# Normalising the last pair in units of 512 rows, on ScalarE and VectorE

### Which function is being tuned?

```python
xa = ssp(x)                                  # ssp(v) = softplus(v) - ln 2
g = rbf @ W_k2f
xi = ssp(xa @ W_i + b_i)
xj_feat = ssp(xa @ W_j + b_j)
m = xi + segment_sum(g * xj_feat[idx_j], idx_i)
for l in range(3):
    y = ssp(m)
    m = m + (ssp(y @ W_res1[l] + b_res1[l]) @ W_res2[l] + b_res2[l])
m = ssp(m)
h = u * x + (m @ W_out + b_out)
v = x + h
out = (v - mean(v)) / sqrt(var(v) + 1e-5)    # along the 128 features
```

### What was edited?

The loop over the pairs stays as it is. For the last pair alone VectorE's statistics are signalled in halves of a group; Pool works out variance plus epsilon and its power -0.5 on 4 columns at a time, and nothing else. ScalarE normalises the first group (activation Identity with a scale and a bias per row), VectorE the second. VectorE's instructions are put in a new order, and each half is stored alone, ScalarE's two first.

```diff
@@ -420,10 +430,13 @@
             sp.wait_ge(s_out[0], 16 * i)
             sp.wait_ge(s_out[1], 16 * i)
-            store(i, LAST, 0)
-            store(i, LAST, 1)
-            sp.wait_ge(s_out[0], 16 * PAIRS)
-            sp.wait_ge(s_out[1], 16 * PAIRS)
+            for q in range(2):
+                for h in range(2):
+                    sp.wait_ge(s_ldve if q else s_lact, h + 1)
+                    sp.dma_start(out[LAST + q * GROUP:LAST + (q + 1) * GROUP, :]
+                                 .rearrange("(p j) f -> p j f", j=TILES)[:, 4 * h:4 * h + 4, :],
+                                 z[:, q, 4 * h:4 * h + 4, :]).then_inc(s_lout, 16)
+            sp.wait_ge(s_lout, 4 * 16)
         @block.gpsimd
@@ -556,7 +569,14 @@
                 pair(i)
             pair(PAIRS - 1, last=True)
             for q in range(2):
-                normalise(PAIRS - 1, q)
+                for h in range(2):
+                    half = slice(4 * h, 4 * h + 4)
+                    pool.wait_ge(s_lmv, 2 * q + h + 1)
+                    nc.gpsimd.tensor_tensor(out=veps[:, q, half], in0=mv[:, q, half, 1], in1=eps_row[:, half],
+                                            op=ALU.add).then_inc(s_lve, 1)
+                    pool.wait_ge(s_lve, 2 * q + h + 1)
+                    nc.gpsimd.tensor_tensor(out=rstd[:, q, half], in0=veps[:, q, half], in1=minus_half[:, half],
+                                            op=ALU.pow).then_inc(s_lrs, 1)
         @block.scalar
@@ -736,6 +756,12 @@
                 all_pairs(short=True)
             with act.Else():
                 all_pairs(short=False)
+            for h in range(2):
+                act.wait_ge(s_lsh, h + 1)
+                for j in range(4 * h, 4 * h + 4):
+                    last = nc.scalar.activation(z[:, 0, j, :], z[:, 0, j, :], ACT.Identity, bias=shift[:, 0, j:j + 1],
+                                                scale=rstd[:, 0, j:j + 1])
+                last.then_inc(s_lact, 1)
         @block.vector
@@ -1011,13 +1037,53 @@
                 all_pairs(short=True)
             with dve.Else():
                 all_pairs(short=False)
-            for q in range(2):
-                for h in range(2):
-                    add_x(PAIRS - 1, q, h)
-            for q in range(2):
-                row_stats(PAIRS - 1, q, 0)
-                row_stats(PAIRS - 1, q, 1)
-                mean_variance(PAIRS - 1, q)
+            def last_stats(q, h):
+
+                dve.wait_ge(s_z, 2 * (2 * (PAIRS - 1) + q) + h + 1)
+                for j in range(4 * h, 4 * h + 4):
+                    last = nc.vector.bn_stats(stats[:, q, j, :], z[:, q, j, :])
+                last.then_inc(s_lst, 1)
+
+            def last_mean_variance(q, h):
+
+                dve.wait_ge(s_lst, 2 * q + h + 1)
+                dve.sem_inc(s_dpass, 1)
+                for j in range(4 * h, 4 * h + 4):
+                    last = nc.vector.bn_aggr(mv[:, q, j, :], stats[:, q, j, :])
+                last.then_inc(s_lmv, 1)
+
+            def last_shift(h):
+
+                half = slice(4 * h, 4 * h + 4)
+                dve.wait_ge(s_lrs, h + 1)
+                nc.vector.scalar_tensor_tensor(out=shift[:, 0, half], in0=mv[:, 0, half, 0], scalar=-1.0,
+                                               in1=rstd[:, 0, half], op0=ALU.mult, op1=ALU.mult).then_inc(s_lsh, 1)
+
+            def last_normalise(h):
+
+                dve.wait_ge(s_lrs, 2 + h + 1)
+                dve.sem_inc(s_dpass, 1)
+                for j in range(4 * h, 4 * h + 4):
+                    last = nc.vector.tensor_scalar(z[:, 1, j, :], z[:, 1, j, :], mv[:, 1, j, 0:1], rstd[:, 1, j:j + 1],
+                                                   ALU.subtract, ALU.mult)
+                last.then_inc(s_ldve, 1)
+
+            add_x(PAIRS - 1, 0, 0)
+            add_x(PAIRS - 1, 0, 1)
+            last_stats(0, 0)
+            add_x(PAIRS - 1, 1, 0)
+            last_mean_variance(0, 0)
+            last_stats(0, 1)
+            last_stats(1, 0)
+            last_mean_variance(0, 1)
+            add_x(PAIRS - 1, 1, 1)
+            last_mean_variance(1, 0)
+            last_shift(0)
+            last_stats(1, 1)
+            last_shift(1)
+            last_mean_variance(1, 1)
+            last_normalise(0)
+            last_normalise(1)
         @block.tensor
```

More of the change, by code:

```diff
@@ L252, in gnn_kernel @@
         s_out = [sem("stored_A"), sem("stored_B")]
+        s_lst = sem("last_stats_ready")
+        s_lmv = sem("last_mean_var_ready")
+        s_lve = sem("last_var_eps")
+        s_lrs = sem("last_rstd_ready")
+        s_lsh = sem("last_shift_ready")
+        s_lact = sem("last_normalised_by_scalar")
+        s_ldve = sem("last_normalised_by_vector")
+        s_lout = sem("last_stored")
         block = ctx.enter_context(nc.Block())
```

### Where does the old version spend its time?

One profiled execution on the slowest core, in us unless ns is written; L12 is line 12 of the kernel. 1 busy time (PEld: TensorE's weight loads), 2 busy tenths in 40 slices (PEclk: granted clock), 3 DMA queues, 4 the chain that ended last, 5 costly groups with the idle time before them and its releaser, 6 DMA issues.

```text
span 2248.3 us, 39120 instructions
## 1 busy us (share of the span) xinstructions
PE 2016.7 (90%) x9573; PEld 1263.1 (56%) x9695; DVE 1721.1 (77%) x4310; ACT 1965.3 (87%) x3726; POOL 1710.7 (76%) x1863
## 2 busy tenths in 40 slices
PE   3777999999960499999999999999999999999996
PEld 2767998999960244444444444444444444444443
DVE  2566998999960288888888888888888888888886
ACT  2566998999950499999999999999999999999995
POOL 7772776777756456667988888888888888888886
PEclk8888999999985699999999999999999999999998
DMA  8999998999953222333333334433334334433331
GB/s 305 395 403 376 258 272 230 259 264 262 261 141 27 51 103 103 112 112 129 124 136 144 140 149 149 149 143 121 129 138 149 140 149 149 149 129 128 135 140 66
DMA packets 140329, 388.93 MB, mean 173 GB/s; under 512 B 18619, under 2 KB 52135, under 8 KB 135127
## 3 DMA queue, kind: packets, MB, share of 16 engines
q1 hardware_dynamic: 97079, 319.28, 39.6%
q0 software_dynamic: 34496, 25.72, 8.1%
q10 hardware_dynamic: 8672, 42.93, 4.7%
HBM read 228.70 MB, written 159.15 MB: 173 GB/s over the span
## 4 chain that ended last, share of the span: by engine, by line
ACT 46%; issue 16%; PE 2%; POOL 2%; ACTq 1%; DMA 1%; DVE 0%; POOLq 0%; SPq 0%; DVEq 0%
ACT e L680 27%; ACT t L691 19%; PE ps L1190 1%; POOL z L532 1%; ACTq L678 1%; PE ps L1199 1%; POOL message_sums L478 0%; DMA xi_nat<-atom_layer_results 0%; POOL rstd L521 0%; PE ps L1172 0%; ACTq L695 0%; DMA message_sums<-comb,rows 0%; DMA xj_nat<-message_sums 0%; DVE ug L942 0%; POOL x_ring L495 0%
## 5 line engine op out<-in xcount | busy, mean ns | idle before, releaser
L1190 PE MATMUL ps<-ug,w 128*128 128x512 f32 x2352 | 1145.2, 609 | 16.0 <-DVE ug L942 0.5
L942 DVE SCALAR_TENSOR_TENSOR ug<-t,ps 128x512 f32<-128x512 f32 x1176 | 772.5, 684 | 296.3 <-ACT t L691 281.9
L680 ACT ACTIVATE e<-ps 128x512 f32<-128x512 f32 x1372 | 785.2, 623 | 111.9 <-PE ps L1172 111.4
L1190 PEld LDWEIGHTS ps<-ug,w 128*128 128x128 f32 x2352 | 396.4, 188 | 569.3 <-DVE ug L942 480.4
L691 ACT ACTIVATE t<-e,expb 128x512 f32<-128x512 f32 x686 | 513.0, 755 | 1.6
L691 ACT ACTIVATE t<-e 128x512 f32<-128x512 f32 x686 | 451.0, 657 | 1.6
L478 POOL DMA_INDIRECT message_sums<-comb,rows x196 | 313.2, 1598 | 142.5 <-issue 139.8
L532 POOL TENSOR_SCALAR z<-z,rstd,shift 128x128 f32<-128x128 f32 x784 | 339.8, 456 | 20.8 <-POOL shift L527 20.8
L495 POOL TENSOR_TENSOR x_ring<-x_ring,u 128x1024 f32<-128x1024 f32 x98 | 230.6, 2383 | 93.0 <-DMA x_ring<-in_x_dram 93.0
L511 POOL TENSOR_TENSOR xj_nat<-xj_nat,xi_nat 128x1024 f32<-128x1024 f32 x78 | 184.8, 2369 | 141.0 <-DMA xi_nat<-atom_layer_results 141.0
L502 POOL TENSOR_TENSOR x_ring<-x_ring,brow 128x1024 f32<-128x1024 f32 x98 | 231.4, 2396 | 0.0
(11 more groups left out here) (121 smaller groups left out, 2442.1 us busy)
## 6 DMA issues: line engine op xcount, KB each, us to landing
x_ring<-in_x_dram SPq DMA_DIRECT2D x196, 512.0 KB, 5.6
xj_nat<-message_sums SPq DMA_DIRECT2D x98, 512.0 KB, 4.0
out_dram<-z SPq DMA_DIRECT2D x98, 512.0 KB, 2.6
message_sums<-start_rows ACTq DMA_DIRECT2D x40, 1024.0 KB
atom_layer_results<-z SPq DMA_DIRECT2D x78, 512.0 KB, 4.1
xi_nat<-atom_layer_results SPq DMA_DIRECT2D x78, 512.0 KB, 5.6
srow<-source_rows SPq DMA_DIRECT2D x49, 256.0 KB
message_sums<-z SPq DMA_DIRECT2D x20, 512.0 KB, 22.0
```

The source lines that it names most:

```text
L680: nc.scalar.activation(e[:, q, h * HALF:(h + 1) * HALF], ps[:, bank(s, q) + h, :], ACT.Exp, **kw).then_inc(s_exp, 1)
L942: nc.vector.scalar_tensor_tensor(out=target[:, q, half], in0=t[:, q, half], scalar=CAP, in1=ps[:, lo + h, :], op0=ALU.min, op1=ALU.max).th ...
L1190: nc.tensor.matmul(ps[:, bank(s, q) + h, :], w, ug[:, q, h * HALF:(h + 1) * HALF], start=bool(s % 2) and apart(s, q, h), stop=True, skip_g ...
```

### How long did it take before?

| what | us |
|---|---|
| median of 3 runs | 2247.56 (2246.45 to 2250.74) |
| profiled execution, own time | 2250.07 |
| its span | 2248.3 |
| ScalarE (ACT) busy | 1965.3 |
| VectorE (DVE) busy | 1721.1 |
| Pool (GpSimd) busy | 1710.7 |
| TensorE (PE) busy | 2016.7 |

### Faster or slower?

The edit hardly moved the run time (-0.33%).

Over 20 runs of each the changed kernel took 2243.6 us in the median (2237.04 to 2254.17) and the kernel before 2251.47 (2244.33 to 2257.98). The ratio is 0.9967, with a 95% interval of 0.9955 to 0.9979: of 2251.47 us that is 7.4 us off, 4.7 to 10.1 by the interval (the medians lie 7.9 us apart). The profiled execution of the changed kernel took 2244.39 us, its span is 2242.6 us.

What follows compares the result with a forecast made beforehand. Bound behind the last pair's products: a serial chain of VectorE's sums and statistics, Pool, last store. Shorter chain and store save 7.9 or 5.9 us; leaning to the first with contention and hops, 7.3 off 2247.56 gives 2240.3 us, range 2237.6 to 2243.2.

Steps and rivals of the forecast that it cites:

- the base: Kernel before the change: its time taken as 2247.56 us, from which 7.3 us were to come off.
- The main cause of the gain: Pool, last pair: twice 3.46 us of normalising and four small shift operations leave Pool, which ended at 2243.27 us before.
- The new chain: After the last pair's products: last variance near 2233.7 us, Pool ends near 2235.1 or 2237.1, VectorE's last half at 2236.1 or 2238.1.
- a power on 4 columns: Pool, last pair: if it costs about half of 1.64 us, Pool keeps up; if still 1.64, four rounds of 2.0 us.
- ScalarE's activation: First group of the last pair: eight activations at about 0.3 us each, certainly under 0.66; ScalarE's half done by about 2235 us.
- The store term: End of the program: the last store is half as large and its 2.3 us wait shrinks by perhaps 0.7 us.
- contention and hops: Tail of the last pair: some contention and new semaphore hops bring the saving from 7.9 us to 7.3 us.
- The way to end slower: ScalarE's first Identity and fresh code start late, all four stores issue past 2244 us, giving about 2250 us; slower: chance 0.03.

### Why was the prediction right in its gain and wrong in its time?

The prediction said 7.3 us off 2247.56, so 2240.3 us with a range of 2237.6 to 2243.2, and that the kernel gets faster. It did get faster, by 7.4 us of 2251.47 by the ratio (4.7 to 10.1 by its interval); the measured 2243.6 us lies 0.4 us outside the range.

**The step that failed is the base.** "7.3 us off 2247.56" took the median of three runs as if it were exact, and the range had no room for its scatter. Over 20 runs, of which those three are the first, the same kernel read 2251.47 us, 3.9 higher, with single runs from 2244.33 to 2257.98; over 25 further runs its median was 2253.92. The same 7.3 us off 2251.47 would have been 2244.2, 0.6 us from the measured time. The profiles, one execution each, show where it scatters. In eight of them, two of the kernel before, one of the changed kernel and five of variants of the last pair, whose work ahead of the tail is the same, the layer loop's first product starts between 756.1 and 765.9 us, and from there VectorE's first sum of the last pair is reached after 1464.4 to 1467.1 us. So most of the scatter in these eight, 9.8 us against 2.7, comes from the first phase, with its gathers and edge messages, and not from the end that was changed. What in that phase varies was not tried and stays open.

**The main cause of the gain was right: Pool's serial normalising.** Before, Pool normalised the two groups one behind the other, 3.46 us each, and its last instruction ended 17.3 us after VectorE's first sum of the last pair. Now it ends 8.7 us after it, and the stretch from that sum to the end of the program fell from 22.3 to 13.7 us, by the same 8.6. Gone from Pool are also its four small shift operations, and it begins 2.0 us earlier after that sum. With the normalising taken off Pool but whole groups and two stores kept, the stretch was 15.0 us (ratio 0.9965): 7.3 of the 8.6. With the finer units and four stores but Pool still normalising, it was 23.2 us (ratio 1.0014): nothing. The units of 512 rows earn their 1.3 us only together with the other engines; that 1.3 us is from single profiles, and the times (ratios 0.9965 without and 0.9967 with them) don't show it.

**The new chain came out right in its end, with misses that cancel.** VectorE's last normalising was forecast to end 10.1 us after the first sum and ended at 9.96. The last variance was forecast at 7.7 us and came at 6.97, 0.7 earlier. Against that, a power on 4 columns was put at half of 1.64 us, 0.82, and took 1.01 to 1.08, so Pool did not quite keep up: it took up the last variance 0.37 us late, still busy with the power before. VectorE's half of 1.0 us took 1.11. ScalarE's activation was put at 0.3 us; eight took 3.18, 0.40 each, and ended 1.1 us ahead of VectorE.

**The store term was wrong in its mechanism.** The prediction ended the program with the last store and gave 0.7 us for its halved size. The store did come in sooner by about that: SyncE was through with its stores 12.4 us after the first sum, against 13.1 with two large ones. But the store doesn't end either kernel, so this is hidden. The end lies about 5.0 us behind Pool's last instruction, in both, because Pool's drain, with which it closes the program, takes that long; SyncE, through with the store, waited 2.1 us for the other engines before and 1.2 after. With the two large stores put back, the stretch was 13.8 us, no different. With one 1.64 us power added on Pool, whose result nobody reads, it was 15.3 us, 1.6 longer; with 0.87 us of such statistics on VectorE ahead of the last store's signal, it stayed at 13.8. The time between the last normalising and the end did shrink, from 5.0 to 3.75 us, but because VectorE, which normalises last now, ends 1.26 us behind Pool. That the store doesn't end the program was in the trace of before already, as that wait of 2.1 us. So it is in part luck that the forecast of 7.3 us lies so near the measured 7.4: the end shortened by 8.6 us in the profiles, 1.3 of them for another reason than the store's 0.7, and the 0.6 us taken off for contention and hops has no counterpart there; the interval of 4.7 to 10.1 us holds both.

**The way to end slower did not occur.** ScalarE's first Identity was feared to start late, behind fresh code. It started at 2234.58 us, 0.04 us behind VectorE's shift that it needs. SyncE's order, with ScalarE's stores first, did not hold up the last store either: SyncE waited for VectorE's last normalising, which ended at 2238.85 us, and issued the store at 2238.9.

### What carries over to other kernels?

At the end of a program, ask which engine closes last, not only which result lands last: an engine that does a small thing late, as Pool here, can hold the end by its own drain, and shortening the stores buys nothing then. Work that hides behind the next iteration may sit on a slow engine, but the last iteration has nothing behind it and should be spread over the engines that have become idle; here, cutting it into finer units paid only once the serial engine was relieved. A gain of a few us in 2,250 has to be forecast on a base with its scatter: the range must hold that of the kernel before as well as that of the change.

### What did the runs show of the hardware?

- In all eight profiles Pool's drain at the end of the program finishes 4.8 to 4.9 us after Pool's last instruction (2243.27 to 2248.1 us before, 2237.59 to 2242.5 with the change, 2234.13 to 2239.0 with a power added), whether that instruction was a normalising of a wide tile or a power on 4 columns. VectorE's drain ends with its last instruction, at 2238.9 us (2237.9 + 1.03) for a last instruction that ends at 2238.85. VectorE took up the result of Pool's last power 0.15 us after the end that the profile gives it, so its result was there by then and the gap lies behind it. Why Pool needs those us was not tried.
- Pool's power took 1.64 us on 8 columns and 1.03 on 4 in the mean. Half the columns thus cost 0.61 us less, and by these two sizes about 0.4 us do not depend on the columns (an estimate).
